# The output projection of six layers as three f32r matmuls per product, its weights through the raw ring

### Which function is being tuned?

```python
def attn_layer(x, Wqkv, qs, ksc, Wo):
    b, n, _ = x.shape
    qkv = x @ Wqkv
    q, k, v = jnp.split(qkv, 3, -1)
    ...
    out = local_attention(q, k, v)
    out = out.transpose(0, 2, 1, 3).reshape(b, n, INNER)
    return out @ Wo
...
for i in range(DEPTH):
    x = attn_layer(shift_tokens(x), Wqkv[i], q_scale[i], k_scale[i], Wo[i]) + x
    x = ffn_layer(shift_tokens(x), ln_g[i], ln_b[i], W1[i], b1[i], W2[i], b2[i]) + x
```

### What does the change do?

The weights of the output projection come as two units per layer through the ring of raw buffers, in one sequence with those of q, k and v, and are split in the same way. The weighed values are split as well: ScalarE writes the rounded part `oth`, VectorE the remainder `otl`. Each product is three f32r matmuls. `weigh` now waits until VectorE has read `ps_o`; `oth` and `otl` have one buffer each, and `wo_done` is counted per quad. The orders of all engines are other ones.

```diff
-PE_ORDER = chain("""wo.0.2 qk.1.1 weigh.1.2 turn.2.2 qk.2.1 weigh.2.2 turn.3.2 wo.1.2 tr.0.1 weigh.3.2 wo.2.2 wo.3.2 qk.3.1
-    tr.1.1 v.0.1 scores.0.1 tr.2.1 v.1.1 xnt.0.2 scores.1.1 hidden.0.2 hidden.1.2 hidden.2.2 tr.3.1 w2.0.2
-    turn.0.1 scores.2.1 xt.0.0 weigh.0.1 turn.1.1 scores.3.1 qk.0.0""")
...
+PE_ORDER = chain("""wo.0.2 turn.3.2 tr.0.1 weigh.2.2 wo.1.2 weigh.3.2 wo.2.2 qk.3.1 wo.3.2 v.0.1 tr.1.1 scores.0.1 tr.2.1
+    v.1.1 xnt.0.2 scores.1.1 hidden.0.2 hidden.1.2 hidden.2.2 turn.0.1 tr.3.1 w2.0.2 scores.2.1 xt.0.0
+    weigh.0.1 scores.3.1 turn.1.1 qk.0.0 qk.1.0 weigh.1.1 qk.2.0 turn.2.1""")
+DVE_ORDER = chain("""qk.2.1 norm_keys.0.1 low_out.3.2 wo.0.2 qk.3.1 row_stats.0.2 mask.0.1 norm_rows.0.2 xnt.0.2 mask.1.1
+    invert.0.1 norm_keys.1.1 up.0.2 up.1.2 low.0.-1 low.2.0 low_wo.0.1 low.3.0 invert.1.1 w2.0.2 mask.2.1
+    xt.0.0 low_out.0.1 mask.3.1 low.4.0 low.1.-1 invert.2.1 qk.0.0 invert.3.1 qk.1.0 low_out.1.1 low.5.0
+    low_wo.1.1 low_out.2.1""")
...
-    wo = sb("wo", [P, 2, PAIRS, DIM])
+    wo_h, wo_l = sb("wo_h", [P, PAIRS, DIM], F32R), sb("wo_l", [P, PAIRS, DIM], F32R)
...
-    oT = sb("oT", [P, 2, PAIRS, P])
+    oth, otl = sb("oth", [P, PAIRS, P], F32R), sb("otl", [P, PAIRS, P], F32R)
...
             if g:
-                pe.wait_ge(o_moved, g)
+                pe.wait_ge(otl_ready, g)
...
         def project_outputs(s, qd):
-            pe.wait_ge(o_moved, QUADS * s + qd + 1)
-            if qd == 0:
-                pe.wait_ge(wo_in[layer(s) % 2], 16 * (layer(s) // 2 + 1))
-                if s:
-                    pe.wait_ge(y_added, s)
+            pe.wait_ge(otl_ready, QUADS * s + qd + 1)
+            if qd % 2 == 0:
+                pe.wait_ge(wo_ready, wo_half(layer(s), qd // 2) + 1)
+            if qd == 0 and s:
+                pe.wait_ge(y_added, s)
             for j in range(2):
                 p = 2 * qd + j
-                mm = pe.matmul(ps_wo[:, 0:DIM], oT[:, s % 2, p, :], wo[:, layer(s) % 2, p, :], start=p == 0, stop=p == PAIRS - 1)
-            if qd == QUADS - 1:
-                mm.then_inc(wo_done, 1)
+                pe.matmul(ps_wo[:, 0:DIM], oth[:, p, :], wo_h[:, p, :], start=p == 0, stop=False)
+                pe.matmul(ps_wo[:, 0:DIM], oth[:, p, :], wo_l[:, p, :], start=False, stop=False)
+                mm = pe.matmul(ps_wo[:, 0:DIM], otl[:, p, :], wo_h[:, p, :], start=False, stop=p == PAIRS - 1)
+            mm.then_inc(wo_done, 1)
...
+        def low_outputs(s, qd):
+            dve.wait_ge(o_moved, QUADS * s + qd + 1)
+            pairs = slice(2 * qd, 2 * qd + 2)
+            ve.tensor_tensor(otl[:, pairs, :], ps_o[:, 0:2, :], oth[:, pairs, :].bitcast(F32), ALU.subtract).then_inc(otl_ready, 1)
...
+        def split_low_wo(l, i):
+
+            pairs = slice(4 * i, 4 * i + 4)
+            dve.wait_ge(wo_hi, wo_half(l, i) + 1)
+            ve.tensor_tensor(wo_l[:, pairs, :].rearrange("p a c -> p (a c)"), raw[:, raw_of((l, "wo", i)), :],
+                             wo_h[:, pairs, :].rearrange("p a c -> p (a c)").bitcast(F32), ALU.subtract).then_inc(wo_ready, 1)
...
+        def split_high_wo(l, i):
+
+            at = LOADED[l, "wo", i]
+            act.wait_ge(raw_in[at % RAW_SLOTS], 16 * (at // RAW_SLOTS + 1))
+            if l:
+                act.wait_ge(wo_done, QUADS * (TILES * l - 1) + 2 * i + 2)
+            sc.copy(wo_h[:, 4 * i:4 * i + 4, :].rearrange("p a c -> p (a c)"), raw[:, at % RAW_SLOTS, :]).then_inc(wo_hi, 1)
...
             act.wait_ge(pv_done, 2 * g + 2)
-            if s >= 2:
-                act.wait_ge(wo_done, s - 1)
-            sc.copy(oT[:, s % 2, 2 * qd:2 * qd + 2, :], ps_o[:, 0:2, :]).then_inc(o_moved, 1)
+            if s:
+                act.wait_ge(wo_done, g - QUADS + 1)
+            sc.copy(oth[:, 2 * qd:2 * qd + 2, :], ps_o[:, 0:2, :]).then_inc(o_moved, 1)
```

More of the change, by code:

```diff
@@ L55, in chain @@
     return work
-PE_ORDER = chain("""wo.0.2 qk.1.1 weigh.1.2 turn.2.2 qk.2.1 weigh.2.2 turn.3.2 wo.1.2 tr.0.1 weigh.3.2 wo.2.2 wo.3.2 qk.3.1
-    tr.1.1 v.0.1 scores.0.1 tr.2.1 v.1.1 xnt.0.2 scores.1.1 hidden.0.2 hidden.1.2 hidden.2.2 tr.3.1 w2.0.2
-    turn.0.1 scores.2.1 xt.0.0 weigh.0.1 turn.1.1 scores.3.1 qk.0.0""")
-DVE_ORDER = chain("""low.5.1 qk.2.1 norm_keys.0.1 wo.0.2 qk.3.1 row_stats.0.2 mask.0.1 norm_rows.0.2 xnt.0.2 mask.1.1
-    invert.0.1 norm_keys.1.1 up.0.2 up.1.2 w2.0.2 invert.1.1 mask.2.1 xt.0.0 low.2.0 mask.3.1 low.3.0
-    low.0.-1 invert.2.1 qk.0.0 invert.3.1 qk.1.0 low.1.-1 low.4.0""")
@@ L67 @@
[L67 to L71, removed]
@@ L72 @@
-SP_ORDER = chain("""shift.0.2 raw.4.0 load_wo.0.1 raw.5.0 raw.1.-1 raw.0.-2 raw.2.-1 load_w2.0.1 load_w1.0.1 raw.3.-1""")
+PE_ORDER = chain("""wo.0.2 turn.3.2 tr.0.1 weigh.2.2 wo.1.2 weigh.3.2 wo.2.2 qk.3.1 wo.3.2 v.0.1 tr.1.1 scores.0.1 tr.2.1
+    v.1.1 xnt.0.2 scores.1.1 hidden.0.2 hidden.1.2 hidden.2.2 turn.0.1 tr.3.1 w2.0.2 scores.2.1 xt.0.0
+    weigh.0.1 scores.3.1 turn.1.1 qk.0.0 qk.1.0 weigh.1.1 qk.2.0 turn.2.1""")
+DVE_ORDER = chain("""qk.2.1 norm_keys.0.1 low_out.3.2 wo.0.2 qk.3.1 row_stats.0.2 mask.0.1 norm_rows.0.2 xnt.0.2 mask.1.1
+    invert.0.1 up.0.2 norm_keys.1.1 up.1.2 low.0.-1 low.2.0 low_wo.0.1 low.3.0 invert.1.1 w2.0.2 mask.2.1
+    xt.0.0 low_out.0.1 mask.3.1 low.4.0 low.1.-1 invert.2.1 qk.0.0 invert.3.1 qk.1.0 low_out.1.1 low.5.0
+    low_wo.1.1 low_out.2.1""")
@@ new lines @@
+ACT_ORDER = chain("""xt.0.1 outputs.0.2 exp.2.2 move.1.2 qk.0.1 exp.3.2 qk.1.1 high_wo.1.2 high.5.1 outputs.1.2 move.2.2
+    high.2.0 qk.2.1 move.3.2 outputs.2.2 high.0.-1 tr.0.1 outputs.3.2 high.3.0 high_wo.0.1 qk.3.1 tr.1.1
+    v.0.1 tr.2.1 exp.0.1 v.1.1 gelu.0.2 gelu.1.2 exp.1.1 tr.3.1 move.0.1 high.1.-1 high.4.0""")
+POOL_ORDER = chain("""add_b2.0.3 normk.1.2 rotate.3.2 normalise.0.2 normq.1.2 normalise.1.2 rope.0.-1 normalise.2.2 rotate.0.1
+    normalise.3.2 rotate.1.1 normk.0.1 normq.0.1 rotate.2.1 deviation.0.2""")
@@ L73 @@
+SP_ORDER = chain("""raw.0.-1 raw.2.0 load_w2.0.2 load_w1.0.2 raw_wo.0.1 raw.3.0 shift.0.2 raw.4.0 raw.1.-1 raw_wo.1.1 raw.5.0""")
 BANK_USES = ("xt", "qk", "v", "tr", "xnt", "hidden", "w2")
@@ L82 @@
 UNIT_WORK = ("raw", "high", "low")
-ONCE_A_LAYER = ("load_wo", "load_w1", "load_w2", "rope")
+ONCE_A_LAYER = ("raw_wo", "high_wo", "low_wo", "load_w1", "load_w2", "rope")
 def half_steps(order):
@@ L169, in stack_phase @@
     xnf_ready, rest_kept, h_ready, y_ready = sem("xnf_ready"), sem("rest_kept"), sem("h_ready"), sem("y_ready")
-    w_ready, zeroed = sem("w_ready"), sem("zeroed")
+    w_ready, wo_ready, otl_ready, zeroed = sem("w_ready"), sem("wo_ready"), sem("otl_ready"), sem("zeroed")
     xth_ready, sq_ready, v_moved, tr_moved = sem("xth_ready"), sem("sq_ready"), sem("v_moved"), sem("tr_moved")
-    exp_done, pt_moved, o_moved, gelu_done, w_hi = (sem("exp_done"), sem("pt_moved"), sem("o_moved"), sem("gelu_done"),
-                                                    sem("w_hi"))
+    exp_done, pt_moved, o_moved, gelu_done = sem("exp_done"), sem("pt_moved"), sem("o_moved"), sem("gelu_done")
+    w_hi, wo_hi = sem("w_hi"), sem("wo_hi")
     minus_ready, rope_part, rope_ready, qk_rotated = sem("minus_ready"), sem("rope_part"), sem("rope_ready"), sem("qk_rotated")
@@ L181, in stack_phase @@
     w1_in, w2_in, b2_in = sem("w1_in"), sem("w2_in"), sem("b2_in")
-    wo_in = [sem("wo_in0"), sem("wo_in1")]
     shift_in = [sem("shift_in0"), sem("shift_in1")]
@@ L235, in later_unit, with wo_half, raw_of, raw_read @@
         return QKV_UNITS * (l - 1) + u
+    def wo_half(l, i):
+        return 2 * l + i
+    LOADS = [((layer(s), idx) if what == "raw" else (layer(s), "wo", idx)) for what, idx, s in half_steps(SP_ORDER)
+             if what in ("raw", "raw_wo")]
+    LOADED = {u: i for i, u in enumerate(LOADS)}
+    def raw_of(unit):
+        return LOADED[unit] % RAW_SLOTS
+    def raw_read(at):
+        unit = LOADS[at]
+        if len(unit) == 2:
+            return w_ready, later_unit(*unit) + 1
+        return wo_ready, wo_half(unit[0], unit[2]) + 1
     def slot(l, u):
@@ L321, in project_outputs @@
         def project_outputs(s, qd):
-            pe.wait_ge(o_moved, QUADS * s + qd + 1)
-            if qd == 0:
-                pe.wait_ge(wo_in[layer(s) % 2], 16 * (layer(s) // 2 + 1))
-                if s:
-                    pe.wait_ge(y_added, s)
+            pe.wait_ge(otl_ready, QUADS * s + qd + 1)
[3 more added lines that the diff above has]
+                pe.wait_ge(y_added, s)
             for j in range(2):
                 p = 2 * qd + j
-                mm = pe.matmul(ps_wo[:, 0:DIM], oT[:, s % 2, p, :], wo[:, layer(s) % 2, p, :], start=p == 0, stop=p == PAIRS - 1)
-            if qd == QUADS - 1:
-                mm.then_inc(wo_done, 1)
+                pe.matmul(ps_wo[:, 0:DIM], oth[:, p, :], wo_h[:, p, :], start=p == 0, stop=False)
+                pe.matmul(ps_wo[:, 0:DIM], oth[:, p, :], wo_l[:, p, :], start=False, stop=False)
+                mm = pe.matmul(ps_wo[:, 0:DIM], otl[:, p, :], wo_h[:, p, :], start=False, stop=p == PAIRS - 1)
```

(47 more changed lines are left out.)

### What did one profiled run look like?

The page is one execution under the profiler, slowest core; times in us unless marked ns, Lnnn a source line. Parts: engine busy times, 40 slices in busy tenths (PEclk is TensorE's granted clock), DMA queues, the critical chain, the costliest instruction groups (busy, mean ns, idle before and its releaser), DMA issues. The chain is left out here.

```text
span 546.7 us, 11069 instructions; the slowest of 8 cores (539.0 to 546.7 us)
## 1 busy us (share of the span) xinstructions
PE 498.3 (91%) x3708; PEld 380.1 (70%) x3723; DVE 356.1 (65%) x1100; ACT 358.2 (66%) x961; POOL 310.9 (57%) x353
## 2 busy tenths in 40 slices
PE   6997798999999999999999999999899988789687
PEld 2665465777777878777787877777687766556466
DVE  2676664769768686868768686867758622476633
ACT  3397037688786968698686978778576961158512
POOL 1087375876747686686847785574756621218600
PEclk8999999999999999999999999999989988999999
DMA  8600091112451024612443024512223000400000
GB/s 239 221 1 2 6 302 60 45 38 79 159 194 63 22 63 154 212 45 78 160 139 119 2 81 156 213 44 78 96 100 139 6 2 6 180 32 1 1 2 19
DMA packets 13760, 48.66 MB, mean 89 GB/s; under 512 B 1940, under 2 KB 5384, under 8 KB 12168
## 3 DMA queue, kind: packets, MB, share of 16 engines
q1 hardware_dynamic: 13704, 47.96, 26.1%
HBM read 46.91 MB, written 0.26 MB: 86 GB/s over the span
## 5 line engine op out<-in xcount | busy, mean ns | idle before, releaser
L635 ACT ACTIVATE probs<-probs,nbias,rn 128x128 f32<-128x128 f32 x192 | 92.6, 486 | 8.2 <-DVE nbias L472 7.9
L725 POOL TENSOR_TENSOR probs<-probs,rinv 128x512 f32<-128x512 f32 x48 | 50.3, 1048 | 76.9 <-DVE rinv L478 76.9
L720 POOL TENSOR_TENSOR rn<-ssc,minus_half 128x8 f32<-128x8 f32 x48 | 85.5, 1780 | 4.0
L378 PE MATMUL ps_mm<-xnT,w 128*128 128x128 f32 (+1 forms) x528 | 64.9, 285 | 4.2 <-DVE xnT L509 4.2
L378 PEld LDWEIGHTS ps_mm<-xnT,w 128*128 128x128 f32 (+1 forms) x528 | 63.0, 198 | 6.5 <-issue 6.5
L710 POOL TENSOR_TENSOR qk_tok<-qk_tok,rot_tmp 128x512 f32<-128x512 f32 x48 | 61.4, 1280 | 8.9 <-DVE rot_tmp L441 8.9
L265 PE MATMUL ps_mm<-wh,xth 128*128 128x512 f32 x144 | 66.2, 460 | 0.0
L603 ACT ACTIVATE squares<-ps_mm 128x512 f32<-128x512 f32 x48 | 28.6, 597 | 50.3 <-PE ps_mm L267 50.3
L267 PE MATMUL ps_mm<-wh,xtl 128*128 128x512 f32 x144 | 57.0, 396 | 0.0
L266 PE MATMUL ps_mm<-wl,xth 128*128 128x512 f32 x144 | 56.9, 395 | 0.0
L466 DVE CUSTOM_DVE_ANT_0 probs<-ps_sim,mask 128x128 f32<-128x128 f32 x192 | 44.2, 286 | 17.7 <-PE ps_sim L281 13.9
(11 more groups left out here) (248 smaller groups left out, 1145.8 us busy)
## 6 DMA issues: line engine op xcount, KB each, us to landing
raw<-in_stack_w SPq DMA_DIRECT2D x30, 512.0 KB, 5.4
w<-in_stack_w SPq DMA_DIRECT2D x6, 1408.0 KB, 10.2
wo<-in_stack_w SPq DMA_DIRECT2D x6, 1024.0 KB, 6.3
w<-in_stack_w SPq DMA_DIRECT2D x6, 768.0 KB, 6.0
first_raw<-in_stack_w SPq DMA_DIRECT2D x6, 512.0 KB, 12.8
ffn_ints<-in_ffn_w SPq DMA_DIRECT2D x3, 768.0 KB, 6.7
raw<-in_c_w SPq DMA_DIRECT2D x3, 512.0 KB, 6.7
a_raw_w<-in_a_w SPq DMA_DIRECT2D x1, 768.0 KB, 8.4
```

Of the source, the lines that this page charges most:

```text
L378: mm = pe.matmul(out[0:width, j * P:(j + 1) * P], w1[:, k, f, 0:width], xnT[:, k, :], start=k == 0, stop=k == KD - 1)
L635: mm = sc.activation(probs[:, qd, c, :], probs[:, qd, c, :], ACT.Exp, bias=nbias[:, qd, c:c + 1], scale=rn[:, s % 2, 0, 4 * qd + c:4 * qd ...
L720: gp.tensor_tensor(rn[:, s % 2, which, heads], ssc[:, s % 2, which, heads], minus_half[:], ALU.pow).then_inc(rn_ready[which], 1)
L725: gp.tensor_tensor(probs[:, qd], probs[:, qd], rinv[:, qd, :].unsqueeze(2).broadcast_to([P, 4, P]), ALU.mult).then_inc(normed, 1)
```

### What were the times without the change?

| what | value |
|---|---|
| median of 3 runs | 548.3 us (545.23 to 549.66) |
| profiled execution, its own time | 548.48 us |
| its span on the slowest core | 546.7 us |
| TensorE busy | 498.3 us (91%) |
| VectorE busy | 356.1 us (65%) |
| ScalarE busy | 358.2 us (66%) |
| GpSimd busy | 310.9 us (57%) |
| granted TensorE clock, mean | 0.981 of full speed |
| DMA queue of the loads | 47.96 MB, 26.1% of 16 engines' span |

### Did it help?

The edit cost 0.81% of the run time.

| | before | changed |
|---|---|---|
| median of 8 runs | 547.75 us (545.23 to 550.85) | 551.66 us (551.01 to 553.25) |
| profiled execution, span of its slowest core | 546.7 us | 549.2 us |
| TensorE busy, whole span | 498.3 us | 491.0 us |
| VectorE busy | 356.1 us | 381.8 us |
| ScalarE busy | 358.2 us | 367.5 us |

The ratio is 1.0081, with a 95% interval from 1.0057 to 1.0104: the changed kernel is slower by 0.8% (the quotient of the two medians is 1.0071). Now and then an execution of any of these kernels runs several per cent longer with a lower granted clock on one die, and the ratios leave those out.

What follows compares the result with a forecast made beforehand. TensorE's work was taken to set the time in the layers. From 548.3 us, 10.1 us saved on the projection and about 4 us of idle given back made 542 us, with 536 to 549 us as the range.

Steps and rivals of the forecast that it cites:

- What shortens TensorE's work there shortens the kernel.: In the layers, 80 to 460 us: TensorE, busy 360.06 of 380 us, sets the time if other engines deliver in time.
- The saving of 10.1 us.: Output projection on TensorE: 96 f32 products at 0.46 us become three f32r matmuls at 0.355 us, saving 0.105 us each.
- ScalarE 12.6 us, VectorE 17.4 + 19.7 us.: Added work: ScalarE rounds 12 weight units; VectorE takes 12 weight remainders (17.4 us) and 48 value remainders (19.7 us).
- VectorE keeps room: In the layers: VectorE's busy share goes from 70% to about 79%, so it still has room.
- About 4 us back: TensorE idle: 0.3 us per half layer between weigh.2 and weigh.3, 12 times, plus 1 us for fuller queues elsewhere.
- the 3.6 us that the prediction put there: Hand-over through ScalarE and VectorE between weigh.2 and weigh.3: 0.3 us of TensorE idle per half layer, 12 times.
- The way to a slower kernel: VectorE's queue late at most quads: 0.41 us exposed at 48 quads, 19.7 us back, 558 us; slower by over 1%: 0.12.

### Why was the prediction wrong?

The main cause first. The change took 1.48 us of work per layer off TensorE, but TensorE's amount of work did not set the time, so the saving turned into waiting: the distance from layer to layer went from 62.40 to 62.66 us. Leaving out another 96 of the changed kernel's matmuls there, about 11.3 us of work, left that distance at 62.69 us and the kernel 1.3% slower than before. What the change added is a step through VectorE between one quad's weighed values and the next, and orders of work that cover this step. With that step taken out (together with its 48 subtractions, and with the last projection moved forward again) the distance was 61.20 us, and the kernel 0.5% faster than before. The new orders have a price of their own: the plain f32 projection in them was 1.4% slower than before, of which the split gave back 0.6% (1.0144 against 1.0081, with overlapping intervals). The visible loss is their later start of the pipeline: from the first transposition of y to the first of the normalised rows it takes 51.6 us instead of 47.1 us.

Point by point:

**"What shortens TensorE's work there shortens the kernel."** This step failed. It was read from TensorE's share of 360 of 380 us. The waits of the same trace showed TensorE waiting for the normalised rows in each of the 12 half layers, 7.7 us in all on the slowest core:

```profile
PE ps_mm L370 <- DVE xn L499: 7.7, 12, 1.6
```

This wait is what a chain leaves: weigh the last quad, round it, project it, add, shift by DMA, take the statistics, normalise, transpose. VectorE also turns the last queries and keys of the next half layer ahead of the statistics, so the chain has a second branch through that product. Cutting about 11.3 us of TensorE's work out of two quads bought nothing, and out of the other two only 0.33 us a layer (62.33 us); other waits came in its place. The Trainium skill, page Perfetto Trace Analysis, section Identifying the Most-Contended Engine, says to optimise the engine with the highest occupancy first, but that for TensorE the busy share of the matmuls is not a good measure, and to judge it by MFU (its arithmetic as a share of the peak) and by the share of its weight loads. In the trace of the kernel before, the weight loads are busy 286.12 of the 380 us and ScalarE 285.09, so by that measure TensorE does not stand out as it does with 360.06, and the runs agree. The Trainium skill, same page, section Optimization Strategy, says to look for the gaps of the engine and for what blocks them. The changed kernel's trace shows such gaps, 0.8 us for the normalised rows and two of 0.7 us for the turned keys in a layer of core 0; in the run whose distance fell to 61.20 us the first of them was gone.

**The saving of 10.1 us.** TensorE's busy time fell by 1.48 us a layer on core 0, 8.9 us in six. By this measure the term is 1.2 us too high; the rows show at least one reason, the first f32r matmul of a quad behind plain f32 work, which takes about 0.2 us to the next one and not 0.12 us. The size was nearly right, but it was not time of the kernel.

**ScalarE 12.6 us, VectorE 17.4 + 19.7 us.** Measured 12.6 us, and 16.9 + 20.1 us. These were right, and so was that VectorE keeps room (288.00 of 380 us busy, 76%), though its whole busy time rose by only 25.7 us. With 48 subtractions on constants in place of the remainders, 29.0 us of load and no hand-over, the distance was still 61.50 us.

**"About 4 us back" for the hand-over.** Wrong in kind and in size. It was sought as a stall of 0.3 us in each half layer between weighing the third and the fourth quad. The orders hide it there, at a price elsewhere: the last product of queries and keys (qk.3) stands between the last quad and its projection. In the changed kernel the time from the start of the last weighing to the add is 3.72 us, and 2.31 us with the hand-over gone and the projection ahead of qk.3. With the hand-over gone and the projection left behind qk.3, the distance was 62.30 us. With the hand-over kept and the projection ahead, it was 63.10 us, with 0.5 us of waiting for the remainder in each half layer. Both have to go for the 1.46 us a layer. Of these 0.30 us are VectorE's load; the other 1.16 us a layer, about 7 us in six, stand against the 3.6 us that the prediction put there.

**The orders were counted as free.** This step was missing. The plain f32 projection in the new orders was slower than before by 1.4%, with a distance of 63.06 us and a filling (the time from the first transposition of y to the first of the normalised rows) of 51.8 us. The cause of most of it is seen: TensorE waits 2.8 us for GpSimd's first normalised probabilities, ahead of work that was ready. With that one piece moved back the filling was 48.0 us, but the steady distance rose from 62.66 to 63.12 us, so the order trades one for the other. Of the 4.5 us about 3 are the wait and what follows from it: on the one core whose granted clock was 1.00 in both stretches of 10 us from 80 to 100 us, the filling was 50.1 us against 47.2 us on the same core before. The rest went with a lower granted clock on the others.

**The way to a slower kernel.** It was put as 0.41 us of VectorE's remainder exposed at each of 48 quads, 558 us in all. That the kernel could end slower was right, but the remainders were not open at every quad, and 551.66 us came about in another way.

Split and new orders belong together, so the 3.9 us cannot be given to one of them alone. Against the f32 projection in the same orders the split gains: 1.0081 against 1.0144 (the intervals overlap), and 0.40 us a layer of the 1.4 us that it takes off TensorE. In the old orders, with its entries placed by hand, it lost 12 us a layer. Whether there is an order in which the whole split beats the kernel before is open.

### What carries over to other kernels?

An engine that is busy 95% of a stretch is not shown to set its time: if it waits at the same instruction in each round, work of its own that other engines' work covers can be free, and taking it away then only lengthens that wait or opens others, as here. Before a cheaper form of an operation is costed by its own engine, count the hand-overs that it puts between two steps that must follow each other, and what has to be moved to cover them. Where orders are changed together with the work, compare the filling and the steady distance separately, since an order that improves one can lose the other.

### What did the runs show of the hardware?

The filling also costs clock. On the slowest core of the changed kernel TensorE is busy only 6.50 of the 10 us from 80 us on, and the granted clock of the next 10 us is 0.57. The windows view of that core:

```profile
80.00:90.00 10.00, 6.50 (x44) 4.52 (x43) 4.73 (x21) 6.06 (x20) 5.91 (x6) 0.92 0.00 0
90.00:100.00 10.00, 9.11 (x46) 6.01 (x47) 4.81 (x25) 4.99 (x15) 3.89 (x3) 0.57 0.69 205
```

The figure is a mean of stretches at 2.4 GHz and at 1.2 GHz: four transpositions of the keys (tr.3) take 1.06 us there, and 0.66 us at 1.00. Another core with the same 6.50 us of work kept 1.00 in both stretches. Before the change all eight cores had 1.00 in both, and with turn.0 moved back they had it again. The Trainium skill, page TensorE: Matmul & The Clock Gate, section What's actually happening, says that the throttled state is the default and activity releases it; the fall behind the idle time agrees with that.

A subtraction of 128x256 by VectorE took 0.42 us with one operand in PSUM and one in SBUF (the remainder of the values), every one of 48 on core 0. With both operands read from one table in SBUF, 48 took 0.61 us in the mean, but that is not their usual length: 32 took 0.42 us or less and 11 took 1.13 us. Those 11 all began 0.43 us behind the start of GpSimd's addition of 128x512, which has all its operands in SBUF, and ended 0.28 us after its end:

```profile
226.49 1.28 POOL L755 TENSOR_TENSOR qk_tok<-qk_tok,rot_tmp 128x512 f32<-128x512 f32 x1
226.92 1.13 DVE L611 TENSOR_TENSOR otl<-mask 128x256 fp32r<-128x256 f32 x1
```

In the changed kernel 11 of the remainders stood at the same place beside the same addition, and took 0.42 us with one operand in PSUM. So in these traces that GpSimd instruction held up VectorE's subtraction of two SBUF operands, and not the one with a PSUM operand. Beside GpSimd's power of 128x8 the subtraction on two SBUF operands took 0.42 us too.
